# Four banks for the ternary transposes, and other banks and a split store for the last group

## The edit

The transposes of the ternary weights get four banks (`ps_t`, two of the banks that hold scores later, one of `ps_y`), and the waits for drains between them are gone; the wait for all four drains moves ahead of the first value product, which writes one of these banks. In the last group alone, the last FFN product goes to the scores' bank 0 and is issued ahead of tile 2's projection, and the last projection goes to the scores' bank 1 and does not wait for the drain of the FFN product. The last tile's residual is added by VectorE instead of GpSimd. The last group's store is two: three tiles, then the last tile. The loop's instructions stay as they are.

```diff
--- before.py
+++ after.py
@@ -164,10 +164,12 @@
         ps_t, ps_o = bank("ps_t"), bank("ps_o")
         ps_kv = ps_t[:, 0:KC * PAIR]
         ps_p = [ps_r[:, h, :] for h in range(HPB)]
-        ps_tern = [ps_t[:], ps_p[3]]
+        ps_tern = [ps_t[:], ps_p[3], ps_p[2], ps_y[0]]
         ps_w = [ps_y[0], ps_y[1], ps_o[:], ps_t[:]]
 
         ps_v, ps_u = [ps_p[2], ps_p[3], ps_o[:], ps_o[:]], [ps_o[:], ps_p[0], ps_o[:], ps_y[0]]
+
+        last_psum = [ps_p[0], ps_p[1]]
 
         def pairs(ps):
 
@@ -333,8 +335,10 @@
                         turn_low(t)
 
             over_groups(sp, step)
-            store(groups - 1)
-            sp.wait_ge(o_stored, 16 * groups)
+            for tiles, ready in ((slice(0, TILES - 1), TILES * groups - 1), (slice(TILES - 1, TILES), TILES * groups)):
+                sp.wait_ge(o_ready, ready)
+                sp.dma_start(og[groups - 1][:, tiles, :], o_sb[:, tiles, :]).then_inc(o_stored, 16)
+            sp.wait_ge(o_stored, 16 * (groups + 1))
 
         @block.gpsimd
         def _(pool):
@@ -484,7 +488,6 @@
                     residual(i + 1, 2)
 
             over_groups(pool, step)
-            add_residual(groups - 1, TILES - 1)
 
         @block.scalar
         def _(act):
@@ -514,11 +517,11 @@
                     act.activation(hi[:, k, :], ps_w[n % len(ps_w)], ACT.Copy, scale=w_inv[:, w:w + 1]).then_inc(wt_hi, 1)
                     n += 1
 
-            def drain_ffn(i, j):
+            def drain_ffn(i, j, psum=ps_o[:]):
                 act.wait_ge(ffn_full, TILES * i + j + 1)
                 act.wait_ge(u_small, 3 * (TILES * i + j + 1))
                 wait(act, both_ready, TILES * i + j - 1)
-                act.activation(ffn[:, j % 2, :], ps_o[:], ACT.Copy,
+                act.activation(ffn[:, j % 2, :], psum, ACT.Copy,
                                scale=u_max[:, j:j + 1]).then_inc(ffn_drained, 1)
 
             def step(i, first, last):
@@ -559,7 +562,7 @@
                 if first:
                     for k in range(KC):
                         act.wait_ge(ternt_full, k + 1)
-                        act.activation(tern_t[:, k, :], ps_tern[k % 2], ACT.Copy).then_inc(ternt_done, 1)
+                        act.activation(tern_t[:, k, :], ps_tern[k], ACT.Copy).then_inc(ternt_done, 1)
                     act.wait_ge(wsr_full, 1)
                     act.activation(ws_row[:], ps_y[1], ACT.Copy, scale=HAD / X_SCALE).then_inc(wsr_done, 1)
                 wait(act, y_full, TILES * i)
@@ -630,7 +633,7 @@
                 y_high(3)
 
             over_groups(act, step)
-            drain_ffn(groups - 1, TILES - 1)
+            drain_ffn(groups - 1, TILES - 1, last_psum[0])
 
         @block.vector
         def _(dve):
@@ -649,11 +652,11 @@
                 dve.tensor_scalar(var_eps[:], mv[:, :, 1], LN_EPS, X_SCALE ** -2, ALU.add, ALU.mult).then_inc(ln_stats, 1)
                 dve.tensor_scalar(mean_neg[:], mv[:, :, 0], -1.0, None, ALU.mult).then_inc(ln_stats, 1)
 
-            def add_projections(i, t):
+            def add_projections(i, t, psum=ps_o[:]):
                 dve.wait_ge(wp_full, TILES * i + t + 1)
                 dve.wait_ge(ffn_ready, TILES * i + t + 1)
                 wait(dve, o_ready, TILES * i + t)
-                dve.scalar_tensor_tensor(out=both[:, 0, :], in0=ps_o[:], scalar=g_out[:, 0:1],
+                dve.scalar_tensor_tensor(out=both[:, 0, :], in0=psum, scalar=g_out[:, 0:1],
                                          in1=ffn[:, t % 2, :], op0=ALU.mult, op1=ALU.add).then_inc(both_ready, 1)
 
             def low_part(i, t, lo_ready):
@@ -849,7 +852,10 @@
                 add_projections(i, 2)
 
             over_groups(dve, step)
-            add_projections(groups - 1, TILES - 1)
+            add_projections(groups - 1, TILES - 1, last_psum[1])
+            dve.wait_ge(both_ready, TILES * groups)
+            dve.wait_ge(xb_moved, groups)
+            dve.tensor_tensor(o_sb[:, TILES - 1, :], both[:, 0, :], xb[:, TILES - 1, :], ALU.add).then_inc(o_ready, 1)
 
         @block.tensor
         def _(pe):
@@ -873,9 +879,8 @@
             def transpose_ternary():
                 pe.wait_ge(tern_done, 3 * KC)
                 for k in range(KC):
-                    wait(pe, ternt_done, k - 1)
                     for c in range(KC):
-                        last_t = pe.transpose(ps_tern[k % 2][:, cols(c)], tern[:, c, k * P:(k + 1) * P], ident[:])
+                        last_t = pe.transpose(ps_tern[k][:, cols(c)], tern[:, c, k * P:(k + 1) * P], ident[:])
                     last_t.then_inc(ternt_full, 1)
 
                 pe.wait_ge(wsd_done, KC)
@@ -889,23 +894,26 @@
                     mm = pe.matmul(psum, lhs, rhs, start=(n_at == 0), stop=(n_at == n_mm - 1))
                 return mm
 
-            def project_out(i, t):
+            def project_out(i, t, psum=ps_o[:]):
                 pe.wait_ge(yhi_ready, TILES * i + t + 1)
                 pe.wait_ge(ylo_ready, TILES * i + t + 1)
 
-                pe.wait_ge(ffn_drained, TILES * i + t + 1)
-                split_product(ps_o[:], [
+                if psum is not last_psum[1]:
+                    pe.wait_ge(ffn_drained, TILES * i + t + 1)
+                split_product(psum, [
                     (y[:, t % 2, m * P:(m + 1) * P], wt[:, m, :]) for m in range(KC)
                     for y, wt in ((y_hi, wp_hi), (y_hi, wp_lo), (y_lo, wp_hi))]).then_inc(wp_full, 1)
 
-            def ternary_layer(i, j):
+            def ternary_layer(i, j, psum=ps_o[:]):
                 pe.wait_ge(qt_ready[j], 16 * (i + 1))
                 if j == 0:
                     pe.wait_ge(v_ready, TILES * (i + 1))
+                elif psum is last_psum[0]:
+                    pe.wait_ge(a_ready, 2 * TILES * (i + 1))
                 else:
                     pe.wait_ge(both_ready, TILES * i + j)
                 for k in range(KC):
-                    mm = pe.matmul(ps_o[:], qt[:, j % 2, k, :], tern_t[:, k, :],
+                    mm = pe.matmul(psum, qt[:, j % 2, k, :], tern_t[:, k, :],
                                    start=(k == 0), stop=(k == KC - 1))
                 mm.then_inc(ffn_full, 1)
 
@@ -979,9 +987,9 @@
 
                 hadamard(0)
                 hadamard(1)
-                project_v(0)
                 if first:
                     pe.wait_ge(ternt_done, KC)
+                project_v(0)
                 values_part(1, range(0, 1))
                 denominators()
                 values_part(1, range(1, KC)).then_inc(v_full, 1)
@@ -1057,11 +1065,12 @@
                     if j:
                         ternary_layer(i, j - 1)
                     chunk_values(j)
+                if last:
+                    ternary_layer(i, TILES - 1, last_psum[0])
                 project_out(i, TILES - 2)
 
             over_groups(pe, step)
-            ternary_layer(groups - 1, TILES - 1)
-            project_out(groups - 1, TILES - 1)
+            project_out(groups - 1, TILES - 1, last_psum[1])
 
 
 _INS = ["L0_attn_x", "L0_attn_Wq", "L0_attn_Wk", "L0_attn_Wv", "L0_attn_Wp", "L0_attn_bp", "L0_ffn_weight"]
```

## The program it belongs to

```python
xn = _layernorm(x, axis=-1)
# attention, in chunks of 128 tokens, per head of 32
phi_q = elu(xn @ Wq.T) + 1.0; phi_k = elu(xn @ Wk.T) + 1.0; v = xn @ Wv.T
A = where(tril, phi_q @ phi_k.T, 0.0)
num = A @ v + phi_q @ S_prev            # S_prev: sum of phi_k^T v of all chunks before
den = A.sum(-1) + phi_q @ Z_prev + EPS
attn = (num / den) @ Wp.T + bp
# FFN: Hadamard, 4-bit activations, ternary weights
xq = _quantize_activations(xn @ H)
wq = _ternary_quantize_ste(weight)      # -1, 0 or 1, times one scale per row
ffn = xq @ wq.T
out = x + attn + ffn
```

## The kernel as it stood

| what | value |
| --- | --- |
| median of three runs | 2018.86 us |
| the profiled execution's own time | 2018.41 us |
| its span | 2016.7 us |
| mean granted TensorE clock | 0.993 |
| TensorE busy | 1975.4 us (98%) |
| VectorE, GpSimd, ScalarE busy | 81%, 67%, 59% |
| TensorE's share of the chain that ended last | 93% |
| TensorE busy from 60 to 70 us, granted clock | 5.79 of 10 us, 0.91 |
| from 70 to 80 us, granted clock | 10.00 of 10 us, 0.92 |
| VectorE busy from 80 to 90 us | 9.56 of 10 us |
| TensorE busy in each 10 us from 70 to 150 us | 10.00 |
| TensorE busy from 1990 to 2017 us, granted clock | 17.95 of 27 us, 0.94 |
| last projection, 12 matmuls | 2007.00 to 2009.75 us |
| ternary transposes 5 to 8, ahead of the wait | 64.92 us, 0.60 us in all |

### One profiled run, no edit

The page is one execution under the profiler, slowest core; times in us unless marked ns, Lnnn a source line. Parts: engine busy times, 40 slices in busy tenths (PEclk is TensorE's granted clock), DMA queues, the critical chain, the costliest instruction groups (busy, mean ns, idle before and its releaser), DMA issues.

```text
span 2016.7 us, 61248 instructions
## 1 busy us (share of the span) xinstructions
PE 1975.4 (98%) x24146; PEld 1061.3 (53%) x24146; DVE 1629.5 (81%) x2445; ACT 1194.9 (59%) x2007; POOL 1343.3 (67%) x1186
## 2 busy tenths in 40 slices
PE   4999999999999999999999999999999999999998
PEld 3555555555555555555555555555555555555554
DVE  7888778877778878788878788887788787788785
ACT  4655656656556656556556556565566565566563
POOL 4666766666766666766667666667666667666674
PEclk7999999999999999999999999999999999999999
DMA  4443334443334434344334344433343333443332
GB/s 153 88 99 89 93 75 115 100 102 91 83 85 112 98 94 101 65 105 107 97 89 103 64 115 103 99 91 84 84 115 97 99 96 76 92 110 97 91 84 60
DMA packets 399754, 191.63 MB, mean 95 GB/s; under 512 B 355952, under 2 KB 356080, under 8 KB 399728
## 3 DMA queue, kind: packets, MB, share of 16 engines
q1 hardware_dynamic: 399728, 191.27, 40.0%
HBM read 72.68 MB, written 34.60 MB: 53 GB/s over the span
## 4 chain that ended last, share of the span: by engine, by line
PE 93%; DVE 3%; POOL 1%; issue 1%; DMA 1%; ACT 1%; POOLq 0%; SPq 0%; DVEq 0%; ACTq 0%
PE ps_r L889 32%; PE ps_o L889 18%; PE ps_r L952 8%; PE ps_o L952 8%; PE ps_r L1002 7%; PE ps_y L1042 6%; PE ps_o L908 6%; PE ps_y L1012 4%; PE ps_t L1030 2%; PE ps_y L943 2%; DVE z_cum L743 1%; PE ps_y L889 1%; DVE phi_k L734 0%; POOL y_lo L443 0%; DMA z_cum<-den_rows 0%
## 5 line engine op out<-in xcount | busy, mean ns | idle before, releaser
L542 ACT ACTIVATE phi_e<-ps_r,g_neg 128x512 f32<-128x512 f32 x256 | 175.9, 687 | 309.9 <-PE ps_r L889 307.8
L800 DVE TENSOR_TENSOR a_sb<-ps_r,causal 128x1024 f32<-128x1024 f32 x256 | 300.8, 1216 | 25.9 <-PE ps_r L1002 25.9
L432 POOL TENSOR_TENSOR k_tok<-kt_hi,kt_lo 128x512 f32<-128x512 f16 x128 | 147.4, 1162 | 223.0 <-DVE z_cum L754 223.0
L438 POOL TENSOR_TENSOR ffn<-ffn,ws_row 128x512 f32<-128x512 f32 x128 | 169.3, 1323 | 174.5 <-ACT ffn L521 174.5
L743 DVE TENSOR_TENSOR_SCAN z_cum<-phi_k,z_carry 128x512 f32<-128x512 f32 x128 | 271.4, 2120 | 8.1 <-DVE phi_k L734 0.5
L393 POOL TENSOR_TENSOR o_sb<-both,xb 128x512 f32<-128x512 f32 x128 | 204.7, 1599 | 70.0 <-DVE both L656 70.0
L521 ACT ACTIVATE ffn<-ps_o,u_max 128x512 f32<-128x512 f32 x128 | 87.7, 685 | 233.9 <-PE ps_o L908 233.9
L426 POOL TENSOR_TENSOR k_lo<-phi_k,k_hi 128x512 f16<-128x512 f32 x128 | 204.3, 1616 | 27.4 <-ACT k_hi L530 27.4
L443 POOL TENSOR_TENSOR y_lo<-y_sb,y_hi 128x512 f16<-128x512 f32 x128 | 148.4, 1159 | 109.7 <-ACT y_hi L585 109.7
L384 POOL TENSOR_TENSOR u_round<-u_pair 128x256 f32<-128x256 f32 x256 | 178.4, 729 | 34.0 <-DVE u_pair L764 34.0
L544 ACT ACTIVATE phi_z<-ps_r,phi_scale,g_qk 128x512 f32<-128x512 f32 x256 | 197.5, 771 | 0.0
(11 more groups left out here) (187 smaller groups left out, 4554.8 us busy)
## 6 DMA issues: line engine op xcount, KB each, us to landing
x_in<-in_L_attn_x_dram SPq DMA_DIRECT2D x32, 1024.0 KB, 5.5
z_cum<-den_rows SPq DMA_DIRECT2D x128, 256.0 KB, 4.5
out_dram<-o_sb SPq DMA_DIRECT2D x32, 1024.0 KB, 4.5
xt_hi<-xh SPq DMA_TRANSPOSE x128, 2.4
xt_lo<-xl SPq DMA_TRANSPOSE x128, 2.4
kt_hi<-k_hi SPq DMA_TRANSPOSE x128, 3.8
kt_lo<-k_lo SPq DMA_TRANSPOSE x128, 3.0
qt<-q SPq DMA_TRANSPOSE x128, 2.4
```

The costliest lines, as they stand in the source:

```text
L432: pool.tensor_tensor(k_tok[:, j, :], kt_hi[:, j, :], kt_lo[:, j, :], ALU.add).then_inc(ktok_ready, 1)
L438: pool.tensor_tensor(ffn[:, j % 2, :], ffn[:, j % 2, :], ws_row[:], ALU.mult).then_inc(ffn_ready, 1)
L542: act.activation(phi_e[:, m % 2, :], ps_p[m % 2], ACT.Relu, scale=g_neg[:, w:w + 1]).then_inc(parts, 1)
L800: dve.tensor_tensor(a_sb[:, 2 * b:2 * b + 2, :].rearrange("p m (h n) -> p h m n", h=HPB), ps_r[:, :, 2 * b * CHUNK:2 * (b + 1) * CHUNK].re ...
```

## On the chip

The kernel needs nearly the same time, 0.3% less.

The kernel takes 2012.00 us (median of 9 runs, 2011.10 to 2013.11) against 2018.13 us of the kernel before (9 runs): ratio 0.997, 95% interval 0.996 to 0.9979, so 6.1 us less. The profiled execution took 2012.77 us, with a span of 2011.0 us (before: 2016.7).

A forecast was written before the change was run, and what follows sets the result against it. TensorE was taken to bound the kernel (busy 98% of the span, 93% of the chain of waits). The first group's 1.7 us and the end's 4.5 us sum to 6.2 us less: 2012.7 us, range 2010.4 to 2015.6.

The forecast's parts named there:

- the end of the last group: After the last value product: back-to-back projections, addition on VectorE and a split store move the end some 4.5 us forward.
- The rival: Last store: the second waits for the whole first, then takes 4.5 us; with a longer low-clock spell about 2020 us; slower 0.03.
- what the lower clock takes back in the first group: First value product: part runs at the lower clock after TensorE idles some 2.8 us, taking back 0.5 to 1 us.
- Kept to the end: Between 70 and 150 us TensorE is busy throughout, so the first group's 1.7 us gain lasts to the end.
- the first group's term: First group: value product starts near 70.4 us, not 72.79; less the lower clock's share, a gain of 1.7 us.

## Review

### Why the prediction came out as it did

**The main cause: the end of the last group.** The kernel takes 2012.0 us instead of 2018.1, and most of that gain is there. From the end of the last value product to the end of the span it was 15.23 us before and is 10.40 us after, 4.83 us less, while the spans differ by 5.7 us. With only the last group's part of the change the kernel took 2012.68 us and that stretch 10.41 us; with only the first group's part it stayed at 15.16. The prediction said 4.5 us. Its reasons hold. The last FFN product and the projections run back to back, and the last tile is ready 2.6 us earlier behind the last value product (2.5 predicted; before, the last addition ended at 2011.88, 10.41 us behind it, after at 2008.41, 7.81 us). By the rows, 2.0 us of the 2.6 lie ahead of VectorE's combination and 0.6 us in the addition, which took 1.26 us on GpSimd and takes 0.69 us on VectorE; no run takes these two apart. Then only 256 KB are left to store. With the store put back to one transfer the kernel took 2013.12 us and the stretch 12.57 us, so the split is 2.2 us of it. The rival, that the second store would wait out the first and take 4.5 us of its own, did not happen: it landed 2.2 us after its issue.

**The step that failed: what the lower clock takes back in the first group.** The prediction counted 1.7 us for this group: the value product 2.4 us earlier, less 0.5 to 1 us because part of it would run at the lower of the two clocks. The first number holds: behind the first drain of the ternary weights the product started 4.66 us before and 2.11 us after, 2.55 us sooner. The second was mis-sized: the product takes 5.03 us to the denominators with the wait ahead of it and 3.34 us when TensorE is kept busy through that wait, so the lower clock takes 1.7 us. What is left behind the drain is 0.85 us in the profiles of before and after (7.99 and 7.14 us from the first drain to the denominators), half of what was predicted. It varies: with four banks it was also 7.14 us (only the first group's part) and 6.91 (whole change with one store), with two banks also 8.15 (only the last group's part) and 9.13 (the kernel before, profiled again, where TensorE had waited 4.99 us). By the median execution time the first group's part alone brought 1.7 us, with an interval that holds no change (ratio 0.9984 to 1.0002).

The prediction took the slow transposes of before as the measure (0.5 us lost per four), which makes 0.5 to 1 us some two to five matmuls at 0.21 us lost in each; in the trace after, the spell goes on for eight. The trace of before had the size: its spell lay on eight transposes and the row of scales. With that wait filled the product started 3.39 us behind the first drain instead of 4.66, so the spell had cost 1.3 us there too. The change removed this loss and brought one of 1.7 us in the value product.

Not settled is whether the first drain itself, 0.83 us sooner after than before, has to do with the change. Nothing ahead of the transposes differs in the program, and TensorE came to the first of them 1.15 us sooner already (64.49 before, 63.34 after). Yet the drain came at 66.97 to 67.30 us in all four profiles with four banks and at 67.80 to 68.36 in all four with two. What the traces show ahead of it in those four is slow first matmuls of the keys in three, which no profile with four banks has, and in one a wait of VectorE for the load of the next group's x (1.52 us; one profile with four banks has it too, with 1.24 us).

The granted clock in the 10 us around that product was 0.83 after and 1.00 with the wait filled; 0.43 and 0.22 us from matmul to matmul are its two levels, 1.2 and 2.4 GHz. The Trainium skill, in "TensorE: Matmul & The Clock Gate" (Part 1, "What's actually happening"), puts it so: "the default state is throttled, and activity releases the throttle." The traces agree: the same product at the same place in the program ran at either level according to whether TensorE had worked in the 2.41 us before. In all six profiles where TensorE's wait for the drains was left empty (2.41 to 4.99 us) slow matmuls followed, in neither of the two where it was filled.

**Kept to the end.** The prediction expected the first group's gain to last to the end, since TensorE is busy throughout behind it. Apart from stalls that is so: the stretch from the denominators to the last value product is 1924.5 to 1924.8 us in all profiles once TensorE's waits for VectorE are taken off. In the profile after these were 1.5 us, against 0.6 us before, and so ate the first group's gain there. The 0.9 us wait in the first group is in none of the three other profiles with four banks, so the change does not bring it each time.

**The sum.** 2012.7 us was predicted, 6.2 us less, and 2012.0 measured, 6.1 us less. By the two spans, 5.7 us apart, the end gave 0.3 us more than predicted, the first group 0.85 us less behind its first drain, and two things that no term spoke of nearly cancel: a first drain 0.83 us sooner and stalls 0.9 us longer. The runs of the kernel after spread over 2 us. The close agreement of the total is partly luck and does not confirm the first group's term.

### What to carry to other kernels

In a kernel whose loop is bound by one engine, the two ends of the program are where a few microseconds can be had without touching the loop: a last store cut so that only the last tile waits for the last result, and buffers of other stages that are idle by then to let the last products run back to back. A wait of TensorE can cost more than its length. Behind the waits of 2.41 to 4.99 us here slow matmuls followed each time, behind those of 0.6 and 0.9 us in the first two groups none did. Moving such a wait moves the slow matmuls too, so count the matmuls that follow until they are 0.22 us apart again. Cheap work in the wait can be worth more than shortening it: from the first drain, two banks with the wait filled reached the denominators in 6.72 us, four banks without in 6.91 to 7.14, four banks with in 5.45.

### What the hardware showed that was not expected

The low clock does not always begin where TensorE starts again. After the 2.41 us wait it began 1.3 us into the value product in the profile after (70.72), and with the first matmul (69.40) in the kernel with one store, behind a wait of 2.42 us. Nor does a wait always bring it: ahead of the first group's keys TensorE waits 1.79 to 2.01 us in all eight profiles, and slow matmuls followed in three. In the kernel before, the keys' first matmuls ran 0.43 us apart from 40.83 to 43.82 in one profile and at no point in a second one. The Trainium skill's page "TensorE: Matmul & The Clock Gate" (Part 1, "What's actually happening") calls the count of cold matmuls, those at the low clock, "run-variable", and these profiles agree: eight slow matmuls in the value product after, seven with one store.
